# Four layers of message passing on one core: the casts of the split of z on ScalarE

**Profiler page.** One profiled execution on the slowest core, in us unless ns is written; L12 is line 12 of the kernel. 1 busy time (PEld: TensorE's weight loads), 2 busy tenths in 40 slices (PEclk: granted clock), 3 DMA queues, 4 the chain that ended last, 5 costly groups with the idle time before them and its releaser, 6 DMA issues.

```text
span 10451.4 us, 226397 instructions
## 1 busy us (share of the span) xinstructions
PE 8559.0 (82%) x64328; PEld 7225.1 (69%) x64329; DVE 6421.9 (61%) x13586; ACT 2702.3 (26%) x6347; POOL 6323.1 (60%) x6642
## 2 busy tenths in 40 slices
PE   4877777777777777749998998888888888888888
PEld 3655555555555555549998997777777777777777
DVE  7888888888888888751112223455555555555556
ACT  1444444444444444400000001111111111111110
POOL 3777777777777777730000004777777777777773
PEclk6777787778787877769999997578777888788778
DMA  3555555555555555559998995245555555555557
GB/s 85 160 169 163 170 169 163 170 169 162 171 169 162 172 167 162 166 189 355 355 356 312 378 378 186 66 122 147 147 146 145 147 147 147 144 149 147 145 144 234
DMA packets 916783, 1942.42 MB, mean 186 GB/s; under 512 B 204850, under 2 KB 604736, under 8 KB 865858
## 3 DMA queue, kind: packets, MB, share of 16 engines
q1 hardware_dynamic: 676304, 1603.67, 44.0%
q0 software_dynamic: 213488, 325.21, 13.3%
q10 hardware_dynamic: 26626, 9.63, 0.3%
HBM read 1493.06 MB, written 444.79 MB: 185 GB/s over the span
## 4 chain that ended last, share of the span: by engine, by line
POOL 46%; issue 24%; PE 20%; DVE 5%; DMA 3%; POOLq 1%; ACT 0%; DVEq 0%; ACTq 0%; SPq 0%
POOL rows L664 26%; POOL rows L712 18%; PE ps L2000 16%; DMA rows<-r_table,idx 3%; PE ps L2099 1%; POOL near_got L660 1%; PE ps L1873 1%; DVE act L1493 1%; PE ps L1822 0%; PE ps L1915 0%; DVE big L1089 0%; POOL big L704 0%; PE ps L1894 0%; PE ps L1972 0%; PE ps L1985 0%
## 5 line engine op out<-in xcount | busy, mean ns | idle before, releaser
L712 POOL DMA_INDIRECT rows<-r_table,idx x3128 | 2973.8, 951 | 2776.4 <-ACT idx L738 1859.6
L664 POOL DMA_INDIRECT rows<-q_table,idx x3232 | 3059.8, 947 | 985.0 <-issue 982.9
L2000 PE MATMUL ps<-big,ring 128*128 128x195 bf16 (+1 forms) x19208 | 1707.6, 248 | 186.6 <-DVE big L1402 186.6
L2000 PEld LDWEIGHTS ps<-big,ring 128*128 128x128 bf16 x19208 | 1662.9, 98 | 207.4 <-DVE big L1402 129.2
L798 ACT CAST xh<-ps 128x784 f32 (+1 forms) x1616 | 1340.0, 829 | 1382.0 <-PE ps L1915 1336.8
L2077 PE MATMUL ps<-act,oh 128*128 128x128 f32 x6256 | 1203.6, 352 | 559.1 <-DVE big L1579 533.1
L2077 PEld LDWEIGHTS ps<-act,oh 128*128 128x128 f32 x6256 | 1017.2, 247 | 711.4 <-DVE big L1579 639.0
L1493 DVE TENSOR_TENSOR act<-ps,rows 128x512 f32<-128x512 f32 x782 | 540.6, 691 | 1507.2 <-DMA rows<-r_table,idx 1324.3
L1267 DVE TENSOR_TENSOR oh_hot<-ps,codes 128x1568 bf16<-128x1568 f32 x809 | 1425.9, 1763 | 0.0
L869 ACT ACTIVATE act<-act 128x512 f32<-128x512 f32 x782 | 492.3, 630 | 3323.8 <-DVE act L1493 3314.7
L1873 PE MATMUL ps<-big,ohT 128*128 x9708 | 1289.9, 215 | 5.2 <-DVE ohT L1243 5.1
(11 more groups left out here) (305 smaller groups left out, 7578.2 us busy)
## 6 DMA issues: line engine op xcount, KB each, us to landing
ring<-adjacency SPq DMA_DIRECT2D x196, 1792.0 KB, 8.2
big<-adjacency SPq DMA_DIRECT2D x626, 448.0 KB, 7.7
ring<-adjacency SPq DMA_DIRECT2D x196, 1344.0 KB, 8.2
adjacency<-xh SPq DMA_DIRECT2D x202, 896.0 KB
adjacency<-xh SPq DMA_DIRECT2D x202, 672.0 KB
rel_row<-step_rel SPq DMA_DIRECT2D x405, 256.0 KB
scan_table<-big SPq DMA_DIRECT2D x404, 256.0 KB
rows<-q_table,idx POOLq DMA_INDIRECT x3232
```

The lines of the kernel that those rows point to most:

```text
L664: nc.gpsimd.indirect_dma_start(out=rows0[:, s, k, :], out_offset=None, in_=q_table, in_offset=bass.IndirectOffsetOnAxis(idx[:, s, k:k + 1] ...
L712: nc.gpsimd.indirect_dma_start(out=rows[:, s, k, :], out_offset=None, in_=r_table, in_offset=bass.IndirectOffsetOnAxis(idx[:, s, k:k + 1], ...
L2000: ins = mm(ps[:, k // 2, 0:3 * width], RING["adj"][:, k // 2, source, :], t[:, source, :, :].rearrange("p k f -> p (k f)"), start=source = ...
```

**Timings so far.**

| what | us |
|---|---|
| median of 3 runs | 10455.86 (10452.68 to 10462.23) |
| the profiled execution | 10453.19 |
| its span in the trace | 10451.4 |
| PE busy | 8559.0 (82%) |
| VectorE (DVE) busy | 6421.9 (61%) |
| ScalarE (ACT) busy | 2702.3 (26%) |

**Computes.**

```python
def _sage_conv(x, src, dst, W_l, b, W_r, num_nodes):
    msg = x[src]
    agg = jax.ops.segment_sum(msg, dst, num_segments=num_nodes)
    deg = jax.ops.segment_sum(jnp.ones((src.shape[0],), dtype=x.dtype), dst, num_segments=num_nodes)
    mean = agg / jnp.maximum(deg, 1.0)[:, None]
    return mean @ W_l + b + x @ W_r
...
h = _sage_conv(x, src, dst, W1_l, b1, W1_r, n)
h = jax.nn.relu(h)
out = _sage_conv(h, src, dst, W2_l, b2, W2_r, n)
```

**Patch.** ScalarE, which had no work at this point, makes the two casts of each chunk; VectorE makes the two differences. The f32 rest gets two buffers in place of one. The two loops are written out, so that ScalarE makes the first cast of chunk c and then the second of chunk c - 1, and VectorE the first difference of chunk c and then the second of chunk c - 1. Three semaphores that had served their purpose earlier in the program (`q_staged`, `group_done`, `l0_h`) carry the handoffs, counted on from their final values. TensorE's wait on `piece` keeps its meaning: the last difference of a chunk now adds 4.

```diff
@@ -125,13 +125,18 @@
                         "l3_last0": "sum_rows0", "l3_last1": "sum_rows1", "l3_last2": "sum_rows2", "l3_last3": "sum_rows3",
                         "l3_last4": "sum_table", "l3_last5": "z_stored", "l3_last6": "sum_idx", "l3_pair": "sum_cleared", "l3_strip0": "result"}
 
+        FINISHED = {"z_top": ("q_staged", CHUNKS), "z_mid": ("group_done", GROUP_BATCHES), "z_rest": ("l0_h", CHUNKS)}
+
         def S(name):
-            name = OTHER_BRANCH.get(name, name)
+            name = FINISHED[name][0] if name in FINISHED else OTHER_BRANCH.get(name, name)
             if name not in sems:
                 sems[name] = ctx.enter_context(nc.semaphore(name))
             return sems[name]
 
 
+
+        def earlier(name):
+            return FINISHED[name][1]
 
         adjacency = [dram(f"adjacency{k}", (ADJ_BLOCKS, PART, COUNT_B[k] * PART), BF16) for k in range(2)]
         step_rows = dram("step_rows", (2, MAPPED), I16)
@@ -273,7 +278,7 @@
         PAIR = dict(cat=rows_w[:, 0:2 * PART].rearrange("p (b f) -> p b f", b=2), catT=rows_w[:, 2 * PART:4 * PART],
                     h1T=rows_w[:, 4 * PART:6 * PART], sums=rows_w[:, 6 * PART:6 * PART + 2 * (D + 1)].rearrange("p (b f) -> p b f", b=2),
                     inv=rows_w[:, 7 * PART + 16:7 * PART + 18],
-                    spare=rows_w[:, 8 * PART:8 * PART + CH * D].rearrange("p (g f) -> p g f", f=D), z=squares)
+                    spare=rows_w[:, 8 * PART:8 * PART + 2 * CH * D].rearrange("p (b g f) -> p b g f", b=2, f=D), z=squares)
 
         TURN = dict(hc=rows_w[:, 0:PART].rearrange("p (b f) -> p b f", b=2), hT=rows_w[0:D + 1, PART:3 * PART],
                     rst=rows_w[:, 3 * PART:5 * PART].rearrange("p (b f) -> p b f", b=2),
@@ -880,6 +885,16 @@
                     nc.scalar.copy(PAIR["catT"], ps[:, 2, 0:2 * PART]).then_inc(S("l1_catT"), 1)
                     act.wait_ge(S("l1_hid"), m + 1)
                     nc.scalar.activation(PAIR["h1T"], ps[:, 3, 0:2 * PART], ACT.Relu, bias=b1_col[:, :]).then_inc(S("l1_h1T"), 1)
+                act.wait_ge(S("l1_y"), HALF_B)
+                z_pieces = split(D, BLOCKS)
+                for c in range(CHUNKS + 1):
+                    if c < CHUNKS:
+                        g = slice(c * CH, (c + 1) * CH)
+                        nc.scalar.copy(z_pieces[:, g, 0, :], PAIR["z"][:, g, :]).then_inc(S("z_top"), 1)
+                    if c:
+                        g = slice((c - 1) * CH, c * CH)
+                        act.wait_ge(S("z_rest"), earlier("z_rest") + c)
+                        nc.scalar.copy(z_pieces[:, g, 1, :], PAIR["spare"][:, (c - 1) % 2, :, :]).then_inc(S("z_mid"), 1)
                 source_pair(0)
                 with act.Fori(1, HALF_B) as m:
                     source_pair(m)
@@ -1540,8 +1555,19 @@
                     z_pair(i - 1)
                 z_pair(HALF_B - 1)
                 dve.wait_ge(S("l1_y"), HALF_B)
-                with dve.Fori(0, CHUNKS) as c:
-                    pieces_of(D, bass.ds(c * CH, CH), PAIR["z"][:, bass.ds(c * CH, CH), :], PAIR["spare"], c + CHUNKS)
+                z_pieces = split(D, BLOCKS)
+                for c in range(CHUNKS + 1):
+                    if c < CHUNKS:
+                        g = slice(c * CH, (c + 1) * CH)
+                        if c >= 2:
+                            dve.wait_ge(S("piece"), 4 * (CHUNKS + c - 1))
+                        dve.wait_ge(S("z_top"), earlier("z_top") + c + 1)
+                        vec.tensor_tensor(PAIR["spare"][:, c % 2, :, :], PAIR["z"][:, g, :], z_pieces[:, g, 0, :], ALU.subtract).then_inc(S("z_rest"), 1)
+                    if c:
+                        g = slice((c - 1) * CH, c * CH)
+                        dve.wait_ge(S("z_mid"), earlier("z_mid") + c)
+                        vec.tensor_tensor(z_pieces[:, g, 2, :], PAIR["spare"][:, (c - 1) % 2, :, :], z_pieces[:, g, 1, :], ALU.subtract
+                                          ).then_inc(S("piece"), 4)
                 dve.sem_inc(S("sum_nodes"), 1)
                 vec.memset(TURN["hT"][D:D + 1, :], 1.0)
                 update_pair(0)
```

**Forecast.** The prediction took VectorE's serial chain between the dense passes as the bound: thirteen chunks fall from 43.0 to 13 x 1.41 = 18.3 us, 24.7 less, taking 10455.86 to 10431 us, 8 times in 10 between 10423 and 10444.

**After the run.** Run time stayed within half a per cent, down by 0.3%.

| | before | after |
|---|---|---|
| median, 8 runs each | 10454.86 us (10450.49 to 10462.23) | 10422.51 us (10420.87 to 10424.02) |
| span of the profiled execution | 10451.4 us | 10421.8 us |

The kernel is 32.35 us faster; the ratio is 0.997, with a 95% interval of 0.9961 to 0.9979. That is 0.5 us past the fast end of the predicted range.

What follows compares the result with a forecast made beforehand.

Steps and rivals of the forecast that it cites:

- Only VectorE's chain limits the stretch, and a start that comes earlier moves the end by as much: Between the dense passes only VectorE's chain moves; the second pass is full, so an earlier start moves its end equally.
- ScalarE's casts take at most 0.63 us each and keep ahead of VectorE: In the split, two 128x448 casts stay under 1.26 us a chunk on otherwise idle ScalarE and run a chunk ahead.
- VectorE's two differences need 0.76 + 0.65 = 1.41 us a chunk: In the split, the first difference waits for VectorE's own predecessor (0.76 us), the second for a ready cast (0.65 us).
- The first chunk keeps its time: At the start of the split, the first chunk has nothing to overlap with and keeps nearly its old time.
- The 43.0 us that the prediction started from: Thirteen chunks of the old split, 5490.83 to 5533.83, at 3.31 us each; predicted to become 18.3 us.
- TensorE's matmuls at 1.30 us a chunk fit, barely: In the split, TensorE's seven matmuls for a chunk take 1.30 us, within the estimated 1.41 us a chunk.
- four handoffs of 0.55 us that do not overlap: Slower case in the split: four steps without overlap, 4.72 us a chunk, 18 us more, 10474 us; chance of slower 0.03.
- 24.7 us were forecast for the split: Saving over thirteen chunks of the split: 43.0 us becomes 13 x 1.41 = 18.3 us.

**Why the prediction was right in its direction and short by a quarter.**

Main cause: the split of z between the two dense passes took 17.79 us in place of 46.68, and everything behind it moved up. The first block of the second pass, right behind it, gained 2.04 us more. Of the 28.89 us of the split, writing the loop out is worth 9.90 (with that alone the kernel took 10443.7 us against 10453.9), moving the casts to ScalarE a further 7.94, and having two chunks in flight 11.05. The first two shares depend on the order in which they are taken: with the casts moved first, in loops, the move is worth 11.40 and the writing out 6.44.

Point by point:

- *Only VectorE's chain limits the stretch, and a start that comes earlier moves the end by as much.* Right. The pass behind it kept its clock of 1.00 and its DMA share of 0.98, and three other kernels agree: with the loop written out alone, with the casts moved one chunk at a time, and with that order in loops, the whole took 10.2, 18.5 and 12.6 us less, for splits that were 9.9, 17.8 and 11.4 us shorter.
- *ScalarE's casts take at most 0.63 us each and keep ahead of VectorE.* Right: 0.56 us, and VectorE does not wait for them in the steady part.
- *VectorE's two differences need 0.76 + 0.65 = 1.41 us a chunk.* This step failed: they need 1.20. The 0.76 us had been read as the price of waiting for one's own predecessor, and the 0.65 as the distance of an operation that need not wait. But in the loop every operation waits for the one before, the one at 0.65 us (line 1400) too. With the loop written out, and every operation still waiting, all distances are 0.65 to 0.66 us. The loop's 0.76 us stood where a register operation came between the wait and the operation. And the difference whose operands are long ready starts 0.54 us behind the other, not 0.65. From the end of the first chunk to the end of the last, the trace has 15.1 us where the prediction had 18.3.
- *The first chunk keeps its time.* It was 0.5 us shorter. The 43.0 us that the prediction started from also left out the loop's first turn: from the end of the first chunk to the end of the last the trace of the kernel before has 43.5.
- *TensorE's matmuls at 1.30 us a chunk fit, barely.* A term was left out here: the 1.30 us is a row at a granted clock of 0.50, and the prediction kept it for the whole split. At 1.20 us a chunk it did not fit: 35 matmuls ran one behind the other for 5.46 us, the clock was at 1.00 from 5498 us on, ten microseconds before the split ended, and seven matmuls then took 0.77 us. So the first full block behind the split ran at 1.00 from its start, where before it ran its first 4 us at 0.50. It was done 2.04 us sooner, of which the clock explains most: an estimate from the two rates gives 1.8.
- *On the slower side, four handoffs of 0.55 us that do not overlap.* With one chunk at a time, where only the next chunk's first cast runs ahead, the handoffs measured 0.04 us to ScalarE and 0.10 us back, and that form was still 18.5 us faster than the kernel before; even with loops on both engines it was 12.6 us faster.

In all 24.7 us were forecast for the split and 28.89 measured; with TensorE's 2.04 and 1.4 us that stay unassigned, that makes the 32.35 us, and puts the time at 10422.51 us, 0.5 us past the fast end of the range, 10423.

**What to carry to other kernels.**

In this kernel a short serial stretch on one engine, with the others waiting and a saturated stage behind it, was worth its full length at the end, and it could be priced from the distances between starts in the timeline. Ask what each distance holds: of 3.35 us a chunk here, 0.7 were the loop, its turn and its register operations, which writing out 14 turns removed without moving any work. Moving half of the work to an idle engine gave only part of its gain until the next item was started before the last was finished: one chunk at a time left VectorE idle 0.70 us in every 1.99, two in flight left it none.

**What the runs showed of the hardware.**

A register operation between a wait and the operation behind it showed in the distance. In written-out code, which has no register operation in VectorE's queue during the split, operations that wait for their predecessor start 0.65 to 0.66 us after it. In the loop of the kernel before, the two lines at 0.76 to 0.77 us carry one, which starts only when the predecessor has ended (first at 5488.8 and 5489.6 us, where the predecessors end at 5488.75 and 5489.51). Line 1400, at 0.65 us, carries none, though its wait too is against a computed value; so the wait against a register's value is not by itself what costs the 0.1 us. The register operations (durations in ns, first and last start), and the branch at the turn of the loop:

```profile
L1401 DVEq FUSED_REGOPS  x14: 57/57/57, 5488.8 to 5532.3; - x14
L1402 DVEq FUSED_REGOPS  x14: 57/57/57, 5489.6 to 5533.0; - x14
...
L1543 DVEq COMPARE_BRANCH  x14: 50/56/56, 5490.4 to 5533.9; - x14
```

The turn of the loop took 1.16 us from start to start, 0.51 more than a plain successor. The branch itself is recorded with 56 ns, about a ninth of these 0.51 us. The Trainium skill's page "Advanced Engine Details and Errata", section "Control Flow Timing", puts a compare-and-branch at about 108 ns; the trace has about half of that, and the measurement decides.

In the kernel after, an operation of VectorE with nothing left to wait for began before its predecessor had ended: 0.54 us after its start, where each lasts 0.62. The Trainium skill's page "VectorE: DVE Perf Modes", section "The DRAIN you can't avoid", says that a next operation that is not held starts earlier than the pipeline's drain would let it. The trace agrees. The difference that waits for the operation just before starts 0.65 to 0.66 us after it, some 0.11 us later.

TensorE's granted clock in the split differed with the pace at which VectorE fed it. With the casts moved, one chunk at a time, seven matmuls came every 1.99 us, TensorE idled 0.68 us between them, and the clock stayed at 0.50 (1.2 GHz) to the end of the split:

```profile
5500.00:5522.00 22.00, 14.12 (x77) 9.76 (x77) 13.72 (x22) 11.15 (x22) 0.00 (x0) 0.50 0.23 84
```

In the changed kernel, with seven every 1.20 us, 35 ran one behind the other from 5493.21 us on, and the clock was at 1.00 (2.4 GHz) from 5498 us on. It stayed there through the pass behind, though TensorE then idled 0.43 us in each chunk. No run here changed the pace of the matmuls alone, so that it is the pace that raised the clock is argued from these rows.
